# Attention of a macaron block: value sums over 64 keys instead of 128, heads in the halves of the partitions

### What is the reference?

```python
def _L0_attn_ref(X, Wq, bq, Wkv, bkv):
    W_SEG = 256
    R = 4
    H = 16
    ...
    scores = jnp.einsum('bsqhd,bskhd->bshqk', sq, sk) * scale
    probs = jax.nn.softmax(scores, axis=-1)
    ctx = jnp.einsum('bshqk,bskhd->bsqhd', probs, sv)
    ...
    return out.reshape(B, S, Hid)
```

### Which lines change?

The values stay on their own partitions (`values`, sequence b in half b), written by one operation of VectorE a chunk; a memset at the start fills it with ones, of which the ninth columns stay. The scores put head 0 or 1 of a pair in the halves of the partitions and the two sequences side by side in the columns, by 16 matmuls of 128 columns instead of 8 of 256. The value sums contract the 64 keys of one sequence for one head: 32 matmuls of 9 columns instead of 16 of 18 over 128 partitions. Everything that reads these buffers keeps its shape. The hunks left out only change a count that three engines wait for, once each.

```diff
--- before.py
+++ after.py
@@ -21,7 +21,7 @@
 CLASS_HEADS = HEADS // R
 CLASS_CH = CLASS_HEADS * HEAD_DIM
 ROWS = CLASS_HEADS // 2
-PAIR = 2 * (HEAD_DIM + 1)
+V_DIM = HEAD_DIM + 1
 
 
 
@@ -301,7 +301,7 @@
         qkv = sb("qkv", [P, 3, R, CLASS_CH])
         q_T = sb("q_T", [P, P])
         k_by_head = sb("k_by_head", [P, CLASS_HEADS, P])
-        v_pairs = sb("v_pairs", [P, V_SLOTS, R, ROWS, 2, PAIR])
+        values = sb("values", [P, V_SLOTS, R * CLASS_HEADS, V_DIM])
         row_max = sb("row_max", [P, R * CLASS_HEADS])
         probs = sb("probs", [P, 2, R, CLASS_HEADS * SEQ])
         probsT = sb("probsT", [P, R * ROWS, P])
@@ -461,15 +461,7 @@
             nc.gpsimd.iota(filler_no, [[0, 1]], base=NOBODY, channel_multiplier=0).then_inc(fillers_made, 1)
 
             nc.gpsimd.memset(gate_by_class[:], 0.0).then_inc(blocks_cleared, 1)
-            nc.gpsimd.memset(v_pairs[:], 0.0).then_inc(blocks_cleared, 1)
-            pool.wait_ge(blocks_cleared, 2)
-            for h in range(2):
-                s = slice(h * SEQ, (h + 1) * SEQ)
-                at = h * (HEAD_DIM + 1) + HEAD_DIM
-                for slot in range(V_SLOTS):
-                    columns = v_pairs[s, slot, :, :, :, at:at + 1].rearrange("p r w b o -> p r (w b o)")
-                    nc.gpsimd.memset(columns, 1.0).then_inc(blocks_cleared, 1)
-            pool.wait_ge(blocks_cleared, 2 + 2 * V_SLOTS)
+            nc.gpsimd.memset(values[:], 1.0).then_inc(blocks_cleared, 1)
             pool.wait_ge(numbered, 2)
 
             def add_attended(c):
...
@@ -1003,7 +995,7 @@
                         dve.wait_ge(att_T_done, n - 1)
                         dve.wait_ge(x2_ready, n - 1)
                     mine = attended[:, n % 2]
-                    got = bank[6][:, 0:R * ROWS * PAIR].rearrange("p (w d) -> p w d", d=HEAD_DIM + 1)
+                    got = bank[6][:, 0:R * CLASS_HEADS * V_DIM].rearrange("p (h d) -> p h d", d=V_DIM)
                     done(nc.vector.reciprocal(inv_sum[:], got[:, :, HEAD_DIM]))
                     own()
                     nc.vector.tensor_tensor(mine, got[:, :, 0:HEAD_DIM],
@@ -1042,18 +1034,11 @@
                 if 0 <= j + 2 < CHUNKS:
                     n = j + 2
                     dve.wait_ge(qkv_scaled, n + 1)
-                    for b in range(2):
-                        s = slice(b * SEQ, (b + 1) * SEQ)
-                        for h in range(2):
-                            col = h * (HEAD_DIM + 1)
-
-                            def pair(v):
-                                return v[s].rearrange("p r (w h d) -> p r w h d", h=2, d=HEAD_DIM)[:, :, :, h, :]
-
-                            last = nc.vector.tensor_tensor(
-                                v_pairs[h * SEQ:(h + 1) * SEQ, n % V_SLOTS, :, :, b, col:col + HEAD_DIM],
-                                pair(qkv[:, 2, :, :]), pair(bqkv_sb[:, :, 2 * CLASS_CH:]), ALU.add)
-                    last.then_inc(v_ready, 1)
+                    nc.vector.tensor_tensor(
+                        values[:, n % V_SLOTS, :, 0:HEAD_DIM].rearrange("p (r h) d -> p r h d", r=R),
+                        qkv[:, 2, :, :].rearrange("p r (h d) -> p r h d", d=HEAD_DIM),
+                        bqkv_sb[:, :, 2 * CLASS_CH:].rearrange("p r (h d) -> p r h d", d=HEAD_DIM),
+                        ALU.add).then_inc(v_ready, 1)
                 if 0 <= j - 1 < CHUNKS:
                     dve.wait_ge(att_T_done, j)
                     nc.vector.tensor_copy(att_T[:], bank[0][:, 0:P]).then_inc(att_T_copied, 1)
...
@@ -1281,10 +1266,14 @@
                         pe.wait_ge(y_summed, WORK)
                     for r in range(R):
                         rows_r = slice(r * CLASS_CH, (r + 1) * CLASS_CH)
-                        for b in range(2):
-                            s = slice(b * SEQ, (b + 1) * SEQ)
-                            last = nc.tensor.matmul(classes[s, r, 0:CLASS_HEADS * SEQ], q_T[rows_r, s],
-                                                    k_by_head[rows_r, :, s], start=True, stop=True)
+                        keys = k_by_head[rows_r].rearrange("p (w h) n -> p w h n", h=2)
+                        for h in range(2):
+                            got = classes[h * SEQ:(h + 1) * SEQ, r, 0:CLASS_HEADS * SEQ].rearrange(
+                                "p (w b k) -> p w b k", b=2, k=SEQ)
+                            for b in range(2):
+                                s = slice(b * SEQ, (b + 1) * SEQ)
+                                last = nc.tensor.matmul(got[:, :, b, :], q_T[rows_r, s], keys[:, :, h, s],
+                                                        start=True, stop=True)
                     last.then_inc(scores_done, 1)
 
                 if 0 <= j < CHUNKS:
@@ -1324,11 +1313,12 @@
                     pe.wait_ge(v_ready, j + 1)
                     for s in range(2):
                         pe.wait_ge(probsT_copied, 2 * j + s + 1)
-                        for u in range(4 * s, 4 * s + 4):
+                        for head in range(8 * s, 8 * s + 8):
+                            q = slice(head % 2 * SEQ, (head % 2 + 1) * SEQ)
                             for b in range(2):
-                                q = slice(b * SEQ, (b + 1) * SEQ)
-                                last = nc.tensor.matmul(bank[6][q, u * PAIR:(u + 1) * PAIR], probsT[:, u, q],
-                                                        v_pairs[:, j % V_SLOTS, u // ROWS, u % ROWS, b, :],
+                                k = slice(b * SEQ, (b + 1) * SEQ)
+                                last = nc.tensor.matmul(bank[6][k, head * V_DIM:(head + 1) * V_DIM],
+                                                        probsT[k, head // 2, q], values[k, j % V_SLOTS, head, :],
                                                         start=True, stop=True)
                     last.then_inc(ctx_done, 1)
 
...
```

More of the change, by code:

```diff
@@ L676, in _ @@
             experts(0)
-            act.wait_ge(blocks_cleared, 2 + 2 * V_SLOTS)
+            act.wait_ge(blocks_cleared, 2)
             copy_chunk("attn", 0)
@@ L1129, in _ @@
             bias_by_head()
-            dve.wait_ge(blocks_cleared, 2 + 2 * V_SLOTS)
+            dve.wait_ge(blocks_cleared, 2)
             for j in STEPS:
@@ L1361, in _ @@
             pe.wait_ge(centred, 2)
-            pe.wait_ge(blocks_cleared, 2 + 2 * V_SLOTS)
+            pe.wait_ge(blocks_cleared, 2)
             pe.wait_ge(relu_done, WORK)
```

### Where does the old version spend its time?

One profiled execution on the slowest core, in us unless ns is written; L12 is line 12 of the kernel. 1 busy time (PEld: TensorE's weight loads), 2 busy tenths in 40 slices (PEclk: granted clock), 3 DMA queues, 4 the chain that ended last, 5 costly groups with the idle time before them and its releaser, 6 DMA issues.

```text
span 454.4 us, 13379 instructions
## 1 busy us (share of the span) xinstructions
PE 410.3 (90%) x3915; PEld 389.4 (86%) x3915; DVE 315.9 (70%) x1234; ACT 335.1 (74%) x976; POOL 309.0 (68%) x359
## 2 busy tenths in 40 slices
PE   4999799999999999969988888839799999999993
PEld 4999699999999999957776666729799999999993
DVE  3679588986666666547989999876678655555551
ACT  2222298878888888689998878427688888888871
POOL 2357777777777777684040788878777776777764
PEclk9999999999999999989999999568999999999998
DMA  8991414442344215830000101021533315421110
GB/s 223 339 345 59 127 56 131 118 144 80 98 107 113 69 50 137 235 99 1 2 2 3 44 27 51 26 86 40 155 93 110 105 57 148 127 73 45 36 45 12
DMA packets 54245, 43.39 MB, mean 95 GB/s; under 512 B 9853, under 2 KB 48002, under 8 KB 54176
## 3 DMA queue, kind: packets, MB, share of 16 engines
q1 hardware_dynamic: 44816, 24.41, 20.5%
q0 software_dynamic: 8640, 17.52, 11.3%
q10 hardware_dynamic: 720, 0.61, 0.5%
HBM read 23.82 MB, written 19.62 MB: 96 GB/s over the span
## 4 chain that ended last, share of the span: by engine, by line
PE 75%; DVE 8%; POOL 7%; issue 3%; DMA 2%; ACT 2%; SPq 1%; POOLq 0%; DVEq 0%; ACTq 0%
PE classes L1223 27%; PE bank L1212 18%; PE classes L1212 9%; PE classes L1168 5%; PE bank L1158 4%; POOL sorted_rows L557 3%; PE bank L1202 3%; PE bank L1260 2%; DVE probs L1034 1%; PE bank L1330 1%; DMA x_sb<-in_x 1%; DVE row_max L1032 1%; POOL x_sb L513 1%; PE classes L1286 1%; DMA tile_rows<-sorted_rows 1%
## 5 line engine op out<-in xcount | busy, mean ns | idle before, releaser
L557 POOL DMA_INDIRECT sorted_rows<-x_sb,rows x128 | 124.9, 975 | 60.1 <-issue 23.2
L1223 PE MATMUL classes<-w_sb,hT 128*128 x1136 | 149.5, 275 | 0.4 <-DVE y_rows L965 0.4
L1223 PEld LDWEIGHTS classes<-w_sb,hT 128*128 128x128 f32 x1136 | 137.7, 192 | 0.6 <-issue 0.6
L596 ACT ACTIVATE hT<-bank,stage_w 128x128 f32<-128x128 f32 x380 | 108.9, 371 | 32.5 <-PE bank L1212 32.0
L1212 PE MATMUL bank<-xT,stage_w 128*128 128x128 f32 x760 | 102.1, 278 | 0.5 <-DVE xT L951 0.3
L614 ACT ACTIVATE stage_w<-w_pack 128x516 f32 x142 | 91.6, 649 | 5.5 <-DVEq L917 5.1
L1212 PEld LDWEIGHTS bank<-xT,stage_w 128*128 128x128 f32 x760 | 94.1, 195 | 0.9 <-issue 0.9
L565 POOL DMA_INDIRECT out_x<-y_rows,tile_rows x71 | 70.7, 996 | 25.9 <-issue 12.3
L565 POOL DMA_INDIRECT x<-y_rows,tile_rows x71 | 70.6, 994 | 24.4 <-issue 9.8
L951 DVE COPY xT<-bank 128x128 f32<-128x128 f32 x142 | 41.1, 290 | 65.7 <-PE bank L1202 64.8
L596 ACT ACTIVATE hT<-classes,stage_w 128x128 f32<-128x128 f32 x188 | 53.8, 371 | 17.1 <-PE classes L1212 17.1
(11 more groups left out here) (132 smaller groups left out, 520.0 us busy)
## 6 DMA issues: line engine op xcount, KB each, us to landing
tile_rows<-sorted_rows SPq DMA_DIRECT2D x142, 68.0 KB
x_sb<-x SPq DMA_DIRECT2D x16, 268.0 KB, 5.7
x_sb<-in_x SPq DMA_DIRECT2D x16, 256.0 KB, 6.0
w_pack<-in_w SPq DMA_DIRECT2D x8, 256.0 KB, 5.8
sorted_rows<-x_sb,rows POOLq DMA_INDIRECT x128
w_sb<-in_w SPq DMA_DIRECT2D x8, 256.0 KB, 6.8
sorted_rows<-filler SPq DMA_DIRECT2D x17, 68.0 KB, 5.7
x<-y_rows,tile_rows POOLq DMA_INDIRECT x71
```

Source lines behind the costliest of these rows:

```text
L557: pool.indirect_dma_start(out=sorted_rows, out_offset=bass.IndirectOffsetOnAxis(ap=rows[k][:, t:t + 1], axis=0), in_=x_sb[:, groups[k][0] ...
L596: last = nc.scalar.activation(hT[:, n % HIDDEN, c, :], bank[n % HIDDEN][:, c * P:(c + 1) * P], ACT.Relu, bias=stage_w[:, n % WEIGHT_SLOTS, ...
L1223: last = nc.tensor.matmul(bank[4 + n % 2][:, 0:D], hT[:, n % HIDDEN, c, :], w2_sb[:, bass.ds(expert[i], 1), c, :], start=(c == 0), stop=(c ...
```

### What were the times without the change?

| what | value |
| --- | --- |
| time, median of 3 | 457.48 us (457.43 to 460.05) |
| the profiled execution's own time | 456.25 us |
| its span | 454.4 us |
| TensorE busy in the span | 410.3 us (90%) |
| VectorE busy | 315.9 us (70%) |
| ScalarE busy | 335.1 us (74%) |
| GpSimd busy | 309.0 us (68%) |
| 215 to 225 us, in the attention stage: TensorE, VectorE, ScalarE busy | 9.30, 8.94, 9.56 of 10 us |

### What happened to the run time?

Change in run time: +1.9%.

The changed kernel took 468.8 us (median of 5 executions, 465.7 to 478.5) against 458.2 for the kernel before: ratio 1.019, 95% interval 1.016 to 1.023. On another chip, later, it took 471.8 us (469.2 to 477.6) against 456.9: ratio 1.037 (1.029 to 1.044). It is slower by 2 to 4%.

What follows compares the result with a forecast made beforehand. TensorE and VectorE were taken to bound eight attention steps each: 6.4 us added where TensorE was last, 1.6 where VectorE was late, less about 2 for slack, so 457.5 + 6 = 463.5 us, range 451 to 477.

Steps and rivals of the forecast that it cites:

- The mechanism: In the sixteen attention steps, TensorE's doubled instructions cost 0.8 us a step, against 0.62 us saved on VectorE.
- the middle between two prices: TensorE's value sums and scores in each attention step: 0.8 us more, taken between full instruction cost and overlapping corners.
- the upper price: Each small matmul costs 35 ns whatever its size: value sums 1.1 us more a step, scores up to 0.5 us.
- The evidence for overlap: The scores' sixteen weight loads, busy 0.23 us together, show row groups overlapping; with corners overlapping, sums stay at 1.1 us.
- The scores: TensorE's scores in each attention step: 16 to 32 instructions, 0.69 us before, up to 0.5 us more.
- Half of the steps to each engine: Of sixteen attention steps, VectorE is late in eight (0.2 us left each), TensorE last in eight (0.8 us each).
- What VectorE saved: Value operations in each attention step: 0.91 us becomes 0.29, so 0.62 us is won back where VectorE was late.
- about 2 us for slack: Outside the attention steps' balance, slack elsewhere takes about 2 us off the 8 us added.

### Why was the prediction right in direction and too small in size?

The main cause of the measured outcome: the value sums of a step went from 32 to 64 TensorE instructions and from 1.04 to 1.97 us, in a loop of TensorE and VectorE that sets the length of each step. Put alone into the kernel before, the new sums gave 473.3 us, as much as the whole change (471.8 beside it). With twice the matmuls over all 128 partitions and nothing else changed it was 470.5 us; with half of the new sums left out, 457.6 us. The kernel before took 456.9 and 457.3 us beside these.

- **The mechanism**, that TensorE's added instructions outweigh what VectorE saves, held. The forecast of 463.5 us was 5 to 8 us too low. The misses below all pulled it down, and it was the wide range (451 to 477 us) that held the result, not the sum.
- **The step that failed: the middle between two prices.** The forecast had the sums at 1.1 us more if a small matmul costs the same whatever its size, or nothing more if the two 64x64 corners work beside each other, with up to 0.5 us for the scores, and took 0.8 us together. The sums came at 0.93 us and the scores at 0.12, 1.05 us together, near the upper price: the sums' 1.97 us by 64 are 31 ns an instruction, and 1.04 by 32 was 32.5 ns. Nine columns for eighteen and 64 partitions for 128 saved next to nothing. The evidence for overlap was the scores' weight loads, which sit in four row groups; it didn't carry over to the two corners.
- **The scores** cost 0.12 us a step (0.70 to 0.82 us, with them changed alone), 1.4 us in the median of the whole kernel.
- **Half of the steps to each engine** failed too. The forecast gave half of the sixteen steps to VectorE, as its moments end 0.6 us after the scores in one step and it waits for the scores only 8 times. But that step holds three routing operations of VectorE (249.66 to 250.41 us), which the plain steps don't have, and four more of its waits for the scores stand under other names, so that it waited 12 times from 200 to 290 us:

```profile
DVE raw L778 <- PE classes L1286: 0.7, 2, 0.4
DVE place L828 <- PE classes L1286: 0.6, 2, 0.3
```

- **What VectorE saved** was put at some 0.6 us a step for half of the steps, 5 us. In the plain steps of the kernel before (5.53 us) only VectorE's maximum and shift stand in the loop, 0.70 us each. The four value operations reached it by 0.19 us, as they held up the copy of `att_T` for which TensorE's next transposes wait. With one value operation in place of the four and nothing else changed, a plain step took 5.34 us and the kernel 455.5 us against 456.9, 1.4 us less.
- **A term that was missing: the clock.** In the kernel before, TensorE's granted clock was 1.00 from 205 to 280 us. With the long sums it fell to the 1.2 GHz level for stretches in the middle of the attention: 0.81 from 205 to 220 us and 0.80 from 265 to 290. A step in such a stretch took 8.76 us for 6.39. Executions of the changed kernel ran from a span of 463.9 us at a mean clock of 0.970 to 471.0 at 0.946, and the kernel before has about 454.3 at 0.969. So of the 10.5 and 15 us between the medians of the two sets, some 9.5 are there at the same mean clock and the rest comes with the clock. The split is rough: a mean clock doesn't say which work met the slow stretches, and the trace is of an execution at 0.959, not at 0.970.
- **The sum by steps**, 16 times 0.86 (6.39 less 5.53), would be 14 us, more than the 9.5. The traces show why. ScalarE writes the queries (`q_T`) once a step; from the first of these writes to the last it is 87.7 us in the kernel before and 103.2 us in the changed one, 15.5 more. Three of the fifteen intervals hold a dip of the clock and take 8.87, 9.18 and 8.88 us where they took 5.47, 5.61 and 7.49, 8.4 us more. The other twelve grew by 7.1 us in all, and one of the two longest, with much routing work of VectorE in it, not at all (7.33 to 7.26 us). The span grew by 13.0 us, so 2.5 us came back outside the steps; the forecast had taken off about 2 us for slack without a row to show it.

The Trainium skill, TensorE: Matmul & The Clock Gate, section Back-to-back issue gap, puts matmuls of 1 to 64 columns at one price, an issue floor of about 25 ns. The trace agrees that 9 and 18 columns cost nearly the same, at 31 and 32.5 ns with their weight load. Its section LDWEIGHTS says that a weight load goes by its columns and not by the contraction; that 64 and 128 partitions cost the same here (2.04 us for 64 instructions in both) agrees.

The Trainium skill, TensorEngine Tiling (Array Packing), Key Properties, says that different tiles can load weights and multiply in parallel, and its Theoretical Speedup gives up to 2x for a side of 64 or less. For two 64x64 corners in turn with 9 columns each the measurement shows none of it: 31 ns an instruction, as over the full height. The measurement decides here.

### What carries over to other kernels?

Where matmuls are this small, count instructions, not columns or partitions: padding a contraction with zeros is free if it saves a matmul, and here zeros in half of the partitions halved the count. Before trading work from one engine to another, follow one plain step around its loop and see which of the operations stand in it; the sums stood in it with all their time, the four value operations with 0.19 of their 0.91 us. Take a plain step for it, not one that holds work which few steps have. Look at the granted clock of the stage after adding small matmuls, for it fell here although TensorE was busy for nine tenths of the step before.

### What did the hardware show that was not expected?

- Two corners of 64x64 used in turn gave no overlap: 64 instructions in 1.97 us, the same as 64 over 128 partitions. The scores, in eight tiles of 32x64, did overlap: 32 instructions in 0.74 us are 23 ns apiece, though each streams 128 columns, while the projection's eight with 104 columns over the full array take 134 ns apiece (1.07 us). What sets the 31 ns of the sums wasn't told apart. One difference stays untested: the two corners write the same PSUM buffer (`bank[6]`), the four row groups of the scores each their own 512 columns of `classes`.
- The granted clock fell to the 1.2 GHz level in ten-microsecond windows in which TensorE was busy for 9.4 to 10.0 us (0.72 and 0.70 from 210 to 220 us, in the changed kernel and with the sums alone). These windows hold the slow stretch itself, in which the work takes longer. In the step ahead of the first fall of the changed kernel, 206.23 to 212.47 us at a clock of 1.00, TensorE was busy for 5.68 of 6.24 us, 91%; the plain step of the kernel before, which kept its clock, has 5.15 of 5.53, 93%. The clock fell during the value sums or right behind them, and with the sums back at half their number it stayed at 1.00 from 220 to 280 us. With one value operation alone it fell too in one stretch, 0.66 from 270 to 280 us. What the chip counts there stays open. The Trainium skill, TensorE: Matmul & The Clock Gate, What's actually happening, has the low clock as the default and activity as what lifts it. TensorE's pause in each step did grow, from 0.38 to 0.56 us in the plain ones, and was 1.14 us ahead of the fall at 268 us; whether the pauses or the small matmuls take the clock was not tested.
